# A third PSUM bank for the first 117 units of a scan, and the product added one unit later

### Which function is being tuned?

```python
# first half: x is (1, 4096, 512), N = 16 states
xp = einsum('bld,de->ble', layernorm(x), W_x)        # dt_low | B | C
dt = softplus(einsum('blr,rd->bld', dt_low, W_dt) + b_dt)
def step(h, inp):
    dA = exp(dt_t[..., None] * A)
    h = dA * h + (dt_t * x_t)[..., None] * Bp_t[:, None, :]
    y = einsum('bdn,bn->bd', h, C_t)
    return (h, y)
y = scan(step, h0, xs) + x * D_skip
x1 = x + layernorm(y)
# second half: top 2 of 8 experts, and the shared expert
sh = gelu(xt @ sw1 + sb1) @ sw2 + sb2
sh = sh + gelu(xt @ swd) @ swu
out = routed(xt) + 0.2 * sh
return x1 + layernorm(out)
```

### What does the change do?

Up to unit 116 the units take three banks in turn, the third being psS[0], which "down" needs only from unit 123 on; from unit 117 on there are two again. While there are three, VectorE scans unit g+1 before it multiplies unit g by C, and ScalarE's exponential is for g+3. On TensorE a product is added one step of the loop later, in all 512 units, and with it the skip product of a pass, ScalarE's taking of the sum, the statistics, the first normalisation and the start of the residual. The second of the four GELU bursts of a block moves from step 64 to step 65.

```diff
+WIDE = 117
-BURST_AT = (52, 64, 77, 90)
+BURST_AT = (52, 65, 77, 90)
...
+        def bank(g):
+
+            if g < WIDE:
+                return (psA + psS[0:1])[g % 3]
+            return psA[(g - WIDE) % 2]
...
+            def keep(g):
+                k = g % NU
+                act.wait_ge(s_pd, g + 1)
+                nc.scalar.copy(carry[:, k:k + 1], bank(g)[:, CH - 1:CH]).then_inc(s_cd, 1)
+
             def decay(g):
-                s, n, old = g // NS, g % NS, g - 2
+                s, n, old = g // NS, g % NS, g - (3 if g < WIDE + 2 else 2)
                 if n == 0:
                     loaded(act, s)
+                if g == WIDE + 2:
+                    keep(old - 1)
                 if old >= 0:
-                    k = old % NU
-                    act.wait_ge(s_pd, old + 1)
-                    nc.scalar.copy(carry[:, k:k + 1], psA[g % 2][:, CH - 1:CH]).then_inc(s_cd, 1)
+                    keep(old)
                     act.wait_ge(s_cd, old + 1)
-                nc.scalar.activation(psA[g % 2][:, :], dts[s % 2][:, :], ACT.Exp,
+                nc.scalar.activation(bank(g)[:, :], dts[s % 2][:, :], ACT.Exp,
                                      scale=A_neg[:, s % DT, n:n + 1]).then_inc(s_dA, 1)
...
             for g in range(END):
-                if g + 2 < UNITS:
+                if g + 3 < WIDE + 2:
+                    decay(g + 3)
+                elif WIDE + 2 <= g + 2 < UNITS:
                     decay(g + 2)
...
-                if n == 0 and 0 < s <= PASSES:
+                if n == 1 and 0 < s <= PASSES:
                     take(s - 1)
                 if c > 0:
-                    if k in (5, 6, 7, 8):
-                        norm(c - 1, k - 5)
+                    if k in (6, 7, 8, 9):
+                        norm(c - 1, k - 6)
...
-                if c > 0 and k == 3:
+                if c > 0 and k == 4:
                     for t in range(CT):
                         stats(c - 1, t)
                     aggregate(c - 1)
...
-                if g < UNITS:
-                    recur(g)
+                if g <= WIDE:
+                    if g == 0:
+                        recur(0)
+                    recur(g + 1)
+                    weigh(g)
+                elif g < UNITS:
+                    if g > WIDE + 1:
+                        recur(g)
                     weigh(g)
...
-                if c > 0 and k == 4:
+                if c > 0 and k == 5:
                     inverse(c - 1)
-                if c > 0 and k in (8, 10):
-                    residual(c - 1, k - 8)
+                if c > 0 and k in (9, 11):
+                    residual(c - 1, k - 9)
...
                     after(pe, s_yev, b * BT)
+                    if b == 0:
+                        pe.wait_ge(s_cd, WIDE)
...
             for g in range(END):
-                if g < UNITS:
-                    add(g)
-                    if g % NS == NS - 1:
-                        add_skip(g // NS)
+                if 0 <= g - 1 < UNITS:
+                    add(g - 1)
+                    if g % NS == 0:
+                        add_skip(g // NS - 1)
```

More of the change, by code:

```diff
@@ L692, in _ @@
             decay(1)
+            decay(2)
             def split_hi(i):
@@ L748, in recur @@
             def recur(g):
-                k, q = g % NU, g % 2
+                k, a = g % NU, bank(g)
                 dve.wait_ge(s_dA, g + 1)
@@ L753, in recur @@
                     dve.wait_ge(s_cd, g - NU + 1)
-                nc.vector.tensor_tensor_scan(psA[q][:, :], psA[q][:, :], u[g % U_RING][:, :],
+                nc.vector.tensor_tensor_scan(a[:, :], a[:, :], u[g % U_RING][:, :],
                                              carry[:, k:k + 1], ALU.mult, ALU.add).then_inc(s_h, 1)
@@ L760, in weigh @@
                 C_in(dve, g)
-                nc.vector.tensor_tensor(pr[g % PR_RING][:, :], psA[g % 2][:, :], C_of(g), ALU.mult)\
+                nc.vector.tensor_tensor(pr[g % PR_RING][:, :], bank(g)[:, :], C_of(g), ALU.mult)\
                     .then_inc(s_pd, 1)
```

### What did one profiled run look like?

The page is one execution under the profiler, slowest core; times in us unless marked ns, Lnnn a source line. Parts: engine busy times, 40 slices in busy tenths (PEclk is TensorE's granted clock), DMA queues, the critical chain, the costliest instruction groups (busy, mean ns, idle before and its releaser), DMA issues.

```text
span 3399.2 us, 42977 instructions
## 1 busy us (share of the span) xinstructions
PE 3107.5 (91%) x15139; PEld 2542.5 (75%) x15139; DVE 1826.7 (54%) x2476; ACT 1636.5 (48%) x2978; POOL 1384.4 (41%) x1367
## 2 busy tenths in 40 slices
PE   6455798989889899999999999999999999999997
PEld 3243577777777777788888888888888888888886
DVE  7798989998898995451331331322313313313345
ACT  8654676676667665352342432433423423324343
POOL 2287797988878795311111121021111111211224
PEclk9755799999999999999999999999999999999999
DMA  8949688696968866930330320422312303204354
GB/s 262 304 151 256 176 231 217 201 267 181 261 187 237 214 196 194 271 111 19 81 75 13 104 60 12 120 38 50 99 23 75 78 16 97 65 10 115 75 186 158
DMA packets 277800, 466.31 MB, mean 137 GB/s; under 512 B 31073, under 2 KB 106545, under 8 KB 277586
## 3 DMA queue, kind: packets, MB, share of 16 engines
q1 hardware_dynamic: 209104, 273.30, 27.5%
q0 software_dynamic: 66720, 189.87, 21.1%
q10 hardware_dynamic: 1762, 0.40, 0.1%
HBM read 366.33 MB, written 97.16 MB: 136 GB/s over the span
## 4 chain that ended last, share of the span: by engine, by line
PE 53%; DVE 2%; DMA 2%; issue 1%; ACT 1%; POOL 0%; SPq 0%; POOLq 0%; DVEq 0%; ACTq 0%
PE c_psH L1986 26%; PE c_psY L2027 25%; PE c_psT L1977 1%; DMA out<-d_y 1%; DMA raw<-in_w 1%; PE c_psY L2023 0%; DVE yst L1690 0%; DVE hl L1710 0%; ACT h L1443 0%; DVE hl L1715 0%; DVE wgt L1879 0%; PE c_psT L2086 0%; DVE hh L1709 0%; DMA d_x1p<-x_d 0%; ACT h L1445 0%
## 5 line engine op out<-in xcount | busy, mean ns | idle before, releaser
L1715 DVE TENSOR_TENSOR hl<-h,hh 128x512 fp32r<-128x512 f32 (+1 forms) x400 | 242.9, 607 | 1180.1 <-ACT hh L1447 1179.7
L1445 ACT ACTIVATE h<-c_psH,biases 128x512 f32<-128x512 f32 (+1 forms) x400 | 248.2, 621 | 1040.1 <-PE c_psH L1986 1028.0
L855 POOL TENSOR_TENSOR u<-dtxs,Bt 128x512 f32<-128x512 f32 x512 | 673.4, 1355 | 161.7 <-DVE b_psA L754 147.8
L754 DVE TENSOR_TENSOR_SCAN b_psA<-b_psA,b_few,u 128x512 f32<-128x512 f32 x512 | 657.0, 1283 | 59.3 <-ACT b_psA L619 58.8
L972 PE MATMUL b_psY<-ident,pr 128*128 128x128 f32 x2048 | 348.9, 309 | 208.9 <-DVE pr L761 189.4
L2027 PE MATMUL c_psY<-W2h,hh 128*128 128x512 f32 x1344 | 535.2, 398 | 3.5 <-DVE hl L1715 2.9
L2027 PE MATMUL c_psY<-W2l,hh 128*128 128x512 f32 x1344 | 525.5, 391 | 0.0
L2027 PE MATMUL c_psY<-W2h,hl 128*128 128x512 f32 x1344 | 524.7, 390 | 0.0
L1523 POOL DMA_INDIRECT xrow<-xt_d,slot_lists x80 | 84.7, 1059 | 1052.1 <-PE c_psT L1977 600.3
L972 PEld LDWEIGHTS b_psY<-ident,pr 128*128 128x128 f32 x2048 | 267.9, 157 | 293.5 <-DVE pr L761 239.7
L761 DVE TENSOR_TENSOR pr<-b_psA,Ct 128x512 f32<-128x512 f32 x512 | 354.3, 692 | 19.5 <-DMA Ct<-bc_d 1.8
(11 more groups left out here) (267 smaller groups left out, 5598.9 us busy)
## 6 DMA issues: line engine op xcount, KB each, us to landing
w<-ws_d POOLq DMA_DIRECT2D x224, 512.0 KB, 6.9
raw<-in_w SPq DMA_DIRECT2D x256, 256.0 KB, 2.8
Bt<-bc_d SPq DMA_DIRECT2D x64, 512.0 KB, 14.6
Ct<-bc_d SPq DMA_DIRECT2D x64, 512.0 KB, 18.8
xn<-in_x SPq DMA_DIRECT2D x8, 1024.0 KB, 6.7
xT_d<-xnT SPq DMA_DIRECT2D x8, 1024.0 KB, 12.6
dt_d<-a_dt SPq DMA_DIRECT2D x8, 1024.0 KB, 8.6
dtx_d<-a_dx SPq DMA_DIRECT2D x8, 1024.0 KB, 8.7
```

The costliest lines, as they stand in the source:

```text
L754: nc.vector.tensor_tensor_scan(psA[q][:, :], psA[q][:, :], u[g % U_RING][:, :], carry[:, k:k + 1], ALU.mult, ALU.add).then_inc(s_h, 1)
L855: nc.gpsimd.tensor_tensor(u[g % U_RING][:, :], dtx[s % 2][:, :], Bt[n // TG][:, n % TG, :], ALU.mult)\
L1445: nc.scalar.activation(h32[:, 0:n * P], psH[j % 2][:, 0:n * P], ACT.Gelu, bias=b1[:, j - 1:j])
L1715: nc.vector.tensor_tensor(hl[j % 2][a], h32[a], hh[j % 2][a].bitcast(F32), ALU.subtract)\
```

### How long did it take before?

| | before |
|---|---|
| time, median of 3 runs | 3399.89 us (3395.9 to 3401.99) |
| the profiled execution: time, span | 3400.93 us, 3399.2 us |
| busy over the span: PE, DVE, ACT, POOL | 91%, 54%, 48%, 41% |
| first scan of the stage | at 152.15 us |
| busy from 170 to 255 us, of 85 us: PE, DVE, ACT, POOL | 49.32, 83.47, 44.04, 69.29 us |
| granted TensorE clock from 170 to 255 us | 0.52 |
| busy from 500 to 1160 us, of 660 us: PE, DVE, ACT, POOL | 592.90, 598.95, 444.31, 553.35 us |
| granted TensorE clock from 500 to 1160 us | 0.95 |

### What was predicted before the run?

VectorE was taken to set the pace in the first 117 units, with TensorE nearly full in the later bursts. The terms -14 + 4 - 8 + 4 = -14 us gave about 3386 us, range 3368 to 3396 us.

### Did it help?

About level: a run takes 0.17% less time than it did.

The changed kernel takes 3393.62 us (median of 20 runs, 3387.59 to 3404.64) against 3400.12 us for the kernel before (20 runs): ratio 0.9983, 95% interval 0.9976 to 0.999. That is 6.5 us by the medians, or 0.17% by the ratio, against the 14 us forecast. It lies inside "within 0.2%", to which the forecast gave a chance of 0.16, and inside the range of 3368 to 3396 us, near its upper end. Timed once more on another chip, beside experiments, the change had a ratio of 0.9994 (0.9984 to 1.0005) to the kernel before. Ratios are taken over all runs and are not those of the medians.

The account below looks back on a forecast made before the run.

Parts of the forecast that it names:

- within 0.2%: Outcome class for the whole kernel: time within 0.2% of the kernel before, chance 0.16, beside 0.77 faster and 0.07 slower.
- The third bank: VectorE, first 117 units: another unit's scan between scan and multiplication by C saves 0.12 us a unit, about 14 us.
- 4 us lost where the loads do not follow: Part of VectorE's gain lost: C-table and x loads end no earlier, residual's load starts one unit later; 4 us.
- TensorE only adding products while there are three banks: First 117 units: VectorE sets the pace, busy 83.47 of 85 us, and TensorE only adds products.
- The late residual: From unit 117 on: the later residual costs some 1 us a chunk beyond its 2.3 us wait, 4 us in all.
- TensorE freed from the newest product: From unit 117 on: matrix work starts up to a unit earlier, shortening VectorE's 28.7 us exponential wait; 8 us counted.
- 8 less 4: Stage from unit 117 on: 8 us gained by earlier TensorE work, less 4 us for the later residual.
- The way to the other side: One product buffer less makes VectorE wait for TensorE in bursts; stage after unit 117 loses 25 us, 3411 us; no own chance.

### Why the prediction came out too fast

The forecast was 3386 us, 14 us below the kernel before. The change brought 6.5 us by the medians (3400.12 to 3393.62 us, ratio 0.9983), and on a second chip 3.5 us (3398.99 to 3395.48 us, ratio 0.9994, with an interval that includes 1). The main cause is the residual's load, which the change issues later while the statistics that read it stayed where they were. In the full change VectorE waited 26.1 us for it from 152 to 1320 us; with the statistics alone, and what follows them, moved one step later it waited 3.2 us, and the kernel went from 3395.48 to 3384.77 us on the same chip, 10.7 us by the medians. The second cause is that adding the product later freed TensorE of next to nothing: 8 us were counted for it, and alone it gave none.

**The third bank: the mechanism right, the sum right by luck.** The step was that VectorE hands over from scan to multiplication without its 0.04 us gap and with an overlap instead, 0.12 us a unit, 14 us over 116 units, with 4 us lost where the loads do not follow. In the changed trace the multiplication starts 0.09 us before the scan's end and a unit takes 1.778 us, not 1.925 us. That is 0.147 us a unit and 17 us over 116 units. With the bank alone, and every late move taken back, the kernel took 3397.52 us against 3407.8 us: 0.29%, or 10 us. So 7 us were lost, not 4; both terms were too small, and the difference came out as said. The Trainium skill's page "VectorE: DVE Perf Modes" says in "The DRAIN you can't avoid" that the next operation does not start until the pipeline is empty, and that in its measurement a semaphore after each operation cost nothing extra. The trace agrees only in part: where the multiplication waits for the scan right before it, it starts 0.04 us after that scan's end, and where it waits for the scan before that one, 0.09 us before the end, which is 0.13 us less. The measurement decides; the same section's remark that a next operation that is not held starts earlier fits the second row.

**What is lost in chunk 1: a third of the lead of its first 66 units, and most of what the later ones win.** With the bank up to unit 65 only, the lead was 11.4 us at unit 64, 7.5 us at unit 82 and 8.2 us at unit 122, and the kernel ended 8.2 us faster. So this form lost 3 us. Its ratio is 0.9976, that of the bank up to unit 116 is 0.9971 on another chip, with intervals that overlap: 51 more units with the bank, worth 7.5 us at 0.147 us each, added 2 us by the ratios, which the intervals do not tell from nothing. In chunk 1 (285 to 420 us) VectorE waited 18.0 us for exponentials with the bank up to unit 116, and 6.8 us before the change. The forecast also had TensorE only adding products while there are three banks; from unit 88 it turns the normalised chunk as well.

**The late residual: the step that failed most.** The forecast had it cost "some 1 us a chunk", 4 us in all after unit 117, and part of another 4 us in chunk 1. It had the slack near zero (2.3 us of waiting in 510 us), yet it priced a delay of a whole step, 1.93 us, at about half a step. And the delay is more than a step: the second half of the residual was moved from step 10 to step 11, past GpSimd's first u of the next pass, and that instruction waits for a load. In chunk 4 the two halves were issued 8.38 us apart instead of 3.85 us. The load itself did not become slower: half of the residual took 8.0 us (median) from issue to landing from 420 to 1320 us, and 9.5 us before the change. VectorE's wait for it over that stretch went from 2.9 to 16.6 us in the traces of the first measurement. What it costs in time is 10.7 us with the bank, by the medians; the two profiled executions lie 4.7 us apart, and VectorE waited 18.5 us more for the exponential where it waited 22.9 us less for the residual, so the exact price is open. Without the bank the late moves alone made the kernel 0.43% slower, and with later statistics beside them 0.09% faster, 0.52% or some 18 us of difference, on two chips. Why the price differs between the two forms stays open, and so does whether later statistics would gain something in a kernel without the late moves, which was not run. The Trainium skill's page "DMA: Bandwidth & Descriptors" says in "Issuing engines are not separate DMA queues" that DMAs run on the same 16 engines, whichever engine started them, and interleave. The trace fits as far as it goes: from 420 to 1320 us the queue that GpSimd fills took 42.2% of the 16 engines' time and SyncE's 34.4%. Whether that sharing made the residual late, no run here shows.

**TensorE freed from the newest product: the second step that failed.** The step counted 8 us. TensorE's wait for products did fall, from 40.7 to 12.0 us in the 510 us that were read, but its waits for weights, for ScalarE's take and for the hidden layer's buffer grew, and all its waits together went from 53.2 to 49.6 us. ScalarE's wait for the hidden layer fell from 38.9 to 28.0 us, VectorE's for the exponential only from 28.7 to 26.3 us. With the later product beside the bank, and all that follows it left in place, the kernel had the ratio of the bank alone (0.9971 both). Only with take, normalisations and later statistics moved too may there be something: 3 us without the bank (ratio 0.9991, 0.9982 to 1.0). One wait of an engine was counted as freed time, without its other waits, which grew in its place.

**The sum.** Bank alone 10 us; late moves with enough time for the residual 3 us; together, measured, 14 us (medians 3384.77 and 3398.99 us; ratio 0.9954, from 0.9941 to 0.9967). That this is the forecast's figure is chance, and it is that of a kernel that is not the change. The change as made leaves these statistics where they were and is 10.7 us behind it on that chip: as much as the late moves could bring, and most of what the bank does. The stretch from unit 122 to the last unit shows it directly. The forecast had it 4 us shorter (8 less 4); in the traces of the first measurement it grew from 895.9 to 899.0 us. On the second chip it was 901.9 us before and 896.7 us after, but there the old kernel's execution was 7 us above its median and the changed one's 4.6 us below.

The way to the other side that was named, TensorE lagging with one product buffer less, did not show: VectorE waited for no product buffer in any of these traces. Whether the GELU burst's move from step 64 to step 65 matters was not run apart. A second idea found no support: that GpSimd's inverse, now behind the split of a weight that waits 13.48 us for a store, costs the time. With the inverse alone put ahead of the split the kernel had a ratio of 1.0009 (0.9999 to 1.0019), and a wait of 5.21 us stood in place of that of 8.12 us, because GpSimd's next u still came behind the split; the full change was not timed on that chip.

### What carries over to other kernels?

When a group of steps is moved by one in a loop that several engines follow in order, list each consumer behind the last moved step as well, and look at what each moved instruction now stands behind on its own engine: here one load slid behind an instruction that waits for another load. A consumer that already waits a little (2.3 us in 510 us here) has no slack, and a delay ahead of it shows as waiting (10.1 us in the same stretch). Before a wait is counted as time to be won, add up all the waits of its engine: here TensorE's for products fell by 28.7 us and its sum by 3.6 us. Two instructions of one engine where the second needs the first's result are worth pulling apart by an independent one, if a buffer for it is free even for part of the run: 0.147 us a unit here, of which a good half reached the time.

### What did the runs show of the hardware?

Between two instructions of VectorE a scan followed by the multiplication of its own result took 1.32 us from start to start, a scan followed by that of another bank 1.19 us, with the same 1.28 us of length: 0.13 us for a hand-over of a fresh result. The multiplication itself is shown 0.02 us shorter (0.67 for 0.69 us). The ratio of one and the same kernel to the kernel before was 0.9983 on one chip and 0.9994 on another, 0.11% apart with intervals that overlap; effects of that size cannot be compared between chips here.
